# The softplus of the edge weights behind the first splits, the first query eviction ahead of the attention rows, and 13 idle products ahead of the transposes

## The chip, the cores and the metric

One NeuronCore of a Trainium2 chip runs the whole kernel in one launch. Times are device microseconds of that core. Three executions of the kernel before took 566.20, 567.21 and 567.64 us; the median, 567.21, is its time. A further execution was taken with the profiler; all rows below come from it.

## The reference

The input x is 384 x 1024 in float32, with 6144 edges among 384 nodes, each with an edge type.

- xn is the layer norm of x.
- A graph attention of 16 heads: q, k, v = xn W + b, each projected a second time; the scores get a mask that holds softplus(edge_type_weights) at each edge, minus infinity elsewhere, and on a diagonal place without an edge the softplus of type 4's weight.
- A linear-attention block on xn: q, k, v from Wqkv, elu + 1 on q and k, numerator and denominator, layer norm, a gated feed-forward, layer norm.
- x1 is the sum of x and both, and a switch layer of 8 experts on the layer norm of x1 is added to it.

Two things matter here. The softplus of the four edge-type weights is max(w, 0) + ln(1 + exp(min(w, -w))). And the second block's attention rows are num / (den + 1e-6), added to xn.

## The kernel before

The 384 tokens are three tiles of 128 rows, the 1024 features eight blocks of 128. Weights stream from memory in quarters of 128 x 1024 through a ring of four raw buffers (SP issues the loads). Each quarter is split into a high part, a copy by ScalarE (`prep`, L697, into an fp32r tile), and a low part, the difference, by VectorE (`prep`, L1030). A product then takes three passes over high and low parts, so a projection of 128 output features for all tokens is 24 matmuls of 128x384 (`feature_major`, L1664; the very first is written out by passes at L1699). It accumulates in one of two PSUM banks taken in turn. ScalarE evicts the high part of a projection (`acc_part`, L705), VectorE the low part (L1042), and only then is the bank free; TensorE waits for that before the projection after the next (`open_acc`, L1652).

The order on each engine is written out by hand, and semaphores connect them.

The head: SP loads the three x tiles, then weight quarters, bias, constants and the first edge rows. VectorE computes the statistics of each tile (L1048, L1050), GpSimd the reciprocal deviations (L559, L560), VectorE normalizes (L1069), TensorE transposes (L1693), ScalarE copies the high part out (L718) and VectorE subtracts for the low part (L1030, into the tile big). Then come eight projections for q and eight for k of the linear attention; for these ScalarE takes Exp and Relu of the bank (L731, L732), VectorE combines them (`elu_step`, L1123) and frees the bank, ScalarE makes the high part (L739), VectorE the low part.

The edge-type weights, a tile tw of 128x4, are loaded by a DMA that ScalarE issues (L709). VectorE makes -|w| (L1057, L1058), ScalarE exp, VectorE adds 1 (L1065), ScalarE ln; VectorE finishes the softplus in `edge_weights` (L1080, L1082). VectorE uses it for the value of each edge (`edge_kind`, L1095, L1097), between the first elu steps. GpSimd uses it for the diagonal (L573), adds that to a blank mask table (L576), writes the table out (L577), computes the edges' codes (L586, L588) and scatters the edges (L603). Each `piece` (L1105 to L1114) on VectorE looks for doubled edges.

In the middle: TensorE does the first query projection of the graph attention, then for each token tile the denominator (L1744) and the numerator (L1749) of the linear attention, then the other query projections. VectorE follows with the three tiles' rows (L1188 to L1190, and statistics), and after them with a loop over the eight query projections: the low part of each (`projection`, L1042), the low split of the quarter three ahead (`prep`), and a `piece` behind every second one.

Of the kernel before, what the change touches and what calls it, by code (L numbers as in the profile page):

```python
# [77 lines left out]

EARLY = 5


# [79 lines left out]
def graph_layer(nc, x, rowb, cols, consts, later, src_rows, dst_rows, src_cols, dst_cols, type_cols,  # L161
                type_weights, w_stream, w_experts, switch_w, b12, out):
    with ExitStack() as ctx:
# [27 lines left out]

        with nc.sbuf_tensor("x2_lo_c", [P, 2 * NT * N], F32R) as x2_lo_c:
            pass
        work = sb("work", [P, 2 * NT * N])
# [235 lines left out]
        def _(sp):  # L430
# [18 lines left out]
            for q in range(RING):  # L449
                load(q * P, q, None)  # L450
                if q == 1:
                    sp.dma_start(bias[:, 0:B_E], cols).then_inc(const_in, 16)
                    sp.dma_start(cst[:, P:NCONST], consts[:, P:NCONST]).then_inc(const_in, 16)
# [76 lines left out]
        def _(pool):  # L530
# [40 lines left out]
            pool.wait_ge(ident_set, 1)  # L571
            pool.wait_ge(tw_by_dve, 3)
            then(nc.gpsimd.tensor_scalar(diag[:], ident, tw[:, 3, 3:4], None, ALU.mult))  # L573
# [111 lines left out]
        def _(act):  # L685
# [22 lines left out]

            act.dma_start(tw[:, 0, :], type_weights.partition_broadcast(P)).then_inc(tw_in, 16)  # L709
            act.wait_ge(tw_by_dve, 1)  # L710
            nc.scalar.activation(tw[:, 1, :], tw[:, 1, :], ACT.Exp).then_inc(tw_by_act, 1)
            act.wait_ge(tw_by_dve, 2)
            nc.scalar.activation(tw[:, 1, :], tw[:, 1, :], ACT.Ln).then_inc(tw_by_act, 1)
            prep(0)
# [4 lines left out]
            for j in range(1, RING):  # L719
                prep(j)  # L720

            act.wait_ge(const_in, 32)
# [295 lines left out]
        def _(dve):  # L1018
# [4 lines left out]
            def then(ins):  # L1023

                ins.then_inc(dve_step, 1)
                dve.wait_ge(dve_step, step.add())
# [26 lines left out]
            turn = {q_no: RING, acc: RING, hi_no: RING}  # L1053

            nc.vector.memset(ones_r[:].bitcast(F32), 1.0).then_inc(ones_set, 1)
            dve.wait_ge(tw_in, 16)
            then(nc.vector.tensor_scalar(tw[:, 2, :], tw[:, 0, :], -1.0, None, ALU.mult))  # L1057
            nc.vector.tensor_tensor(tw[:, 1, :], tw[:, 0, :], tw[:, 2, :], ALU.min).then_inc(tw_by_dve, 1)  # L1058
            for t in range(NT + 1):
                if t < NT:  # L1060
                    dve.wait_ge(x_in[t], 16)
                    statistics(t)
                if t == 0:
                    dve.wait_ge(tw_by_act, 1)
                    nc.vector.tensor_scalar(tw[:, 1, :], tw[:, 1, :], 1.0, None, ALU.add).then_inc(tw_by_dve, 1)  # L1065
                if t:
                    u = t - 1
                    dve.wait_ge(rstd_done, u + 1)
                    nc.vector.tensor_scalar(tok[:, u, :], tok[:, u, :], mv[:, u, 0:1], rs[:, u, 1:2],  # L1069
                                            ALU.subtract, ALU.mult).then_inc(xn_done, 1)  # L1070
# [6 lines left out]
            def edge_weights():  # L1077

                dve.wait_ge(tw_by_act, 2)
                then(nc.vector.scalar_tensor_tensor(out=tw[:, 2, :], in0=tw[:, 0, :], scalar=0.0, in1=tw[:, 1, :],  # L1080
                                                    op0=ALU.max, op1=ALU.add))
                nc.vector.tensor_scalar(tw[:, 3, :], tw[:, 2, :], DH ** 0.5, None, ALU.mult).then_inc(tw_by_dve, 1)  # L1082
                dve.wait_ge(tw_by_dve, 3)

# [44 lines left out]

            edge_weights()  # L1130
            for j in range(1, RING):
                prep(j)
            dve.wait_ge(edge_in, 48)
            dve.wait_ge(const_in, 32)
# [48 lines left out]


            for t in range(NT):
                b = 2 + 3 * (t % 2)
                dve.wait_ge(num_ready, t + 1)
                then(nc.vector.tensor_scalar(den[:, 2 * t:2 * t + 1], ps[:, b + 2, 0:1], 1e-6, None, ALU.add))  # L1188
                then(nc.vector.reciprocal(den[:, 2 * t + 1:2 * t + 2], den[:, 2 * t:2 * t + 1]))
                nc.vector.scalar_tensor_tensor(out=tok[:, t, :], in0=whole(b), scalar=den[:, 2 * t + 1:2 * t + 2],  # L1190
                                               in1=tok[:, t, :], op0=ALU.mult, op1=ALU.add).then_inc(num_free, 1)
                dve.wait_ge(num_free, t + 1)
                statistics(t)
                if t < 2:
                    piece(t, (10 + t) * GROUP, late_junk)
# [21 lines left out]

            with repeat(dve, 2, {**turn, pieces: 2, edges: 2, step: 2}) as i:
                for j in range(RING):
                    projection(0, i * RING + j, j, B_Q)  # L1220
                    if j % 2:
                        piece(j // 2, i * (2 * GROUP) + (12 + j // 2) * GROUP, late_junk)
            with repeat(dve, 2, turn) as i:
# [417 lines left out]
        def _(pe):  # L1641
# [44 lines left out]
            turn = {q_no: RING, acc: RING}  # L1686

            pe.wait_ge(ident_set, 1)

# [46 lines left out]
            pe.wait_ge(tm_lo, 2 * NT)  # L1736
            pe.wait_ge(ones_set, 1)
            for t in range(NT):
# [554 lines left out]
```

## Time and profile before

| | |
|---|---|
| median of three runs | 567.21 us |
| profiled execution | 565.37 us |
| its span | 563.6 us |
| TensorE (PE) busy | 538.3 us |
| VectorE (DVE) busy | 345.9 us |
| ScalarE (ACT) busy | 237.8 us |
| GpSimd (POOL) busy | 146.7 us |

The span runs from the first to the last recorded instruction. PE is the matmul side of TensorE, PEld its weight loads. L-numbers are lines of the kernel before. In rows of a timeline, the first number is the start in us and the second the duration; the bracket gives the idle time of that engine just before and what ended it. A wait is named by the instruction that waited and, behind the arrow, the one that released it.

### The profile page before, as it was taken

Reading aid. Unit: us, or ns where it says so; the run is one execution under the profiler, and the core shown is the slowest. Engines: PE = TensorE matmul, PEld = TensorE weight load, DVE = VectorE, ACT = ScalarE, POOL = GpSimd, SP = SyncE. Lnnn points to the kernel's source line nnn. Section 1 sums busy time; section 2 is a strip of 40 time slices with the busy share of each in tenths; the row PEclk is TensorE's granted clock in tenths of the full one; section 3 lists DMA queues with packets and bytes.
Section 4 is the critical chain, followed back from the end, with each engine's and each line's share of the span. In section 5 each row is a group of like instructions: output and inputs, shape, how many; then the busy total and the mean of one; then the engine's idle time right before and its main releaser. Section 6 shows DMA issues by size and latency. Waiting matters only on the chain.

```text
span 563.6 us, 8245 instructions
## 1 busy us (share of the span) xinstructions
PE 538.3 (96%) x3011; PEld 454.0 (81%) x3011; DVE 345.9 (61%) x710; ACT 237.8 (42%) x406; POOL 146.7 (26%) x168
## 2 busy tenths in 40 slices
PE   2999999999899999999999999999999998999995
PEld 2899998899799999998899888888887786633341
DVE  4988887861976444783314387777776776331106
ACT  3655654321133432372244266676767514321110
POOL 3916666750645500000630000010100511000020
PEclk9999999999999999999999999999999999999999
DMA  7855758850063652463399312253459898199964
GB/s 294 269 163 171 194 156 238 192 136 1 0 206 114 198 179 88 137 190 109 123 239 285 117 39 74 76 122 103 115 137 346 235 372 314 63 377 411 411 246 159
DMA packets 34151, 104.29 MB, mean 185 GB/s; under 512 B 5760, under 2 KB 10080, under 8 KB 34112
## 3 DMA queue, kind: packets, MB, share of 16 engines
q1 hardware_dynamic: 28224, 89.95, 47.3%
q0 software_dynamic: 5600, 13.31, 9.3%
q8 instruction: 23, 0.38, 0.3%
q10 hardware_dynamic: 288, 0.53, 0.2%
q14 instruction: 16, 0.13, 0.1%
HBM read 96.60 MB, written 5.60 MB: 181 GB/s over the span
## 4 chain that ended last, share of the span: by engine, by line
PE 92%; DVE 4%; DMA 1%; issue 1%; ACT 1%; ACTq 0%; DVEq 0%
PE ps L1664 44%; PE ps L2064 9%; PE ps L1896 6%; PE ps L1781 6%; PE ps L1678 6%; PE ps L1856 3%; PE ps L1846 3%; PE ps L1749 2%; PE ps L1729 2%; PE ps L1819 2%; PE ps L1865 2%; PE ps L2007 2%; PE ps L2109 1%; DMA tw<-in_type_weights 1%; PE ps L2141 1%
## 5 line engine op out<-in xcount | busy, mean ns | idle before, releaser
L1664 PE MATMUL ps<-big,wsp 128*128 128x384 f32 x1392 | 248.1, 336 | 1.9 <-DVE big L1042 1.6
L1664 PEld LDWEIGHTS ps<-big,wsp 128*128 128x128 f32 x1392 | 240.6, 188 | 4.3 <-issue 4.0
L1030 DVE TENSOR_TENSOR wsp<-raw,wsp 128x1024 fp32r<-128x1024 f32 (+1 forms) x86 | 104.7, 1228 | 48.1 <-ACT wsp L697 36.0
L697 ACT ACTIVATE wsp<-raw 128x1024 fp32r<-128x1024 f32 x76 | 79.3, 1054 | 33.0 <-PE ps L1678 12.2
L603 POOL DMA_INDIRECT edge_table<-ef,eidx x48 | 54.4, 1133 | 33.2 <-DMA edge_table<-ef,eidx 19.0
L705 ACT ACTIVATE big<-ps,bias 128x384 f32 (+1 forms) x32 | 18.6, 582 | 94.2 <-PE ps L1664 79.4
L1042 DVE SCALAR_TENSOR_TENSOR big<-ps,bias,big 128x384 f32 (+1 forms) x32 | 19.7, 617 | 41.9 <-ACT big L705 41.9
L2064 PE MATMUL ps<-blocks 128*64 128x512 f32 x160 | 36.0, 597 | 1.4 <-issue 1.4
L844 ACT ACTIVATE work<-work,snm 128x384 f32<-128x384 f32 x48 | 28.9, 604 | 19.9 <-DVE snm L1299 19.9
L1781 PE MATMUL ps<-wsp,big 128*128 128x512 f32 x144 | 32.8, 390 | 0.0
L1678 PE MATMUL ps<-wsp,big 128*128 128x512 f32 x144 | 32.8, 390 | 0.0
L1781 PEld LDWEIGHTS ps<-wsp,big 128*128 128x128 f32 x144 | 27.0, 188 | 5.6
L1678 PEld LDWEIGHTS ps<-wsp,big 128*128 128x128 f32 x144 | 27.0, 188 | 5.6
L2064 PEld LDWEIGHTS ps<-blocks 128*64 128x64 f32 x160 | 10.9, 137 | 21.8 <-issue 21.5
L1293 DVE CUSTOM_DVE_ANT_0 work<-ps,maskb 128x384 f32<-128x384 f32 x48 | 24.1, 553 | 3.9 <-issue 3.9
L559 POOL TENSOR_SCALAR rs<-mv 128x1 f32<-128x1 f32 x12 | 6.2, 519 | 69.5 <-DVE mv L1050 45.5
L640 POOL DMA_DIRECT2D tok<-rowbuf x3 | 2.8, 934 | 76.7 <-ACT tok L862 76.7
L1105 DVE SCALAR_TENSOR_TENSOR work<-codes,ef,maskb 128x384 f32<-128x384 int32 (+2 forms) x48 | 20.6, 479 | 0.0
L852 ACT ACTIVATE probs_t<-ps 128x1152 f32<-128x1152 f32 x16 | 18.0, 1122 | 3.8 <-PE ps L1846 3.8
L1846 PE MATMUL ps<-cst,work 128*128 128x128 f32 x144 | 18.4, 273 | 0.1
L1896 PE MATMUL ps<-wsp,big 128*128 128x512 f32 x72 | 17.3, 394 | 0.8 <-DVE smx L1293 0.8
L1305 DVE TENSOR_SCALAR work<-work,sinv 128x384 f32<-128x384 f32 x48 | 17.3, 418 | 0.6
(261 smaller groups left out, 698.9 us busy)
## 6 DMA issues: line engine op xcount, KB each, us to landing
raw<-in_w_stream SPq DMA_DIRECT2D x85, 512.0 KB, 4.3
blocks<-in_w_experts SPq DMA_DIRECT2D x64, 512.0 KB, 9.3
rowbuf<-in_rowb POOLq DMA_DIRECT2D x6, 512.0 KB, 7.0
raw_x<-in_w_stream SPq DMA_DIRECT2D x4, 512.0 KB, 4.8
slot_y<-rowbuf POOLq DMA_DIRECT2D x7, 256.0 KB, 5.7
tok<-in_x SPq DMA_DIRECT2D x3, 512.0 KB, 6.5
edges_a<-in_src_rows SPq DMA_DIRECT2D x8, 192.0 KB, 4.4
edges_a<-in_dst_rows SPq DMA_DIRECT2D x8, 192.0 KB, 5.5
```

The lines of the kernel that those rows point to most:

```text
L603: pool.indirect_dma_start(out=table, out_offset=bass.IndirectOffsetOnAxis(ap=eidx[:, c:c + 1], axis=0), in_=ef[:, 3, c:c + 1], in_offset=N ...
L697: nc.scalar.activation(w_split(slot if into is None else into, 0), raw[:, slot, :], ACT.Copy)\
L844: nc.scalar.activation(probs[:, s, t, :], probs[:, s, t, :], ACT.Exp, bias=snm[:, s, t:t + 1], scale=DH ** -0.5, accum_out=ssum[:, s, t:t ...
L1030: return nc.vector.tensor_tensor(dst, value, hi.bitcast(F32), ALU.subtract)
L1105: ins = nc.vector.scalar_tensor_tensor(out=into[k], in0=codes[buf][:, k * P:N], scalar=ef[:, 0, bass.ds(c + k, 1)], in1=maskb[:, k, k * P: ...
L1293: ins = nc.vector.tensor_tensor_reduce(out=probs[:, s, t, :], in0=ps[:, 2 + 3 * s + t, 0:N], in1=maskb[:, t, :], scale=1.0, scalar=3.0 * N ...
L1664: ins = nc.tensor.matmul(ps[:, bank, 0:N], w_split(slot, a)[:, k * P:(k + 1) * P], moving[:, b, k, :], start=(k == 0 and n == 0), stop=(k ...
L1678: ins = nc.tensor.matmul(ps[:, banks + t, :], stationary[:, b, k, t * P:(t + 1) * P], wsp[:, a, slot, kk * HALF:(kk + 1) * HALF], start=(k ...
L1781: ins = nc.tensor.matmul(ps[:, v_bank(group) + t, :].rearrange("p (c n) -> p c n", n=P), feat[3][:, b, k, t * P:(t + 1) * P], v_chunk_of(a ...
L1846: ins = nc.tensor.transpose(ps[:, b + mt, t * P:(t + 1) * P], probs[:, s, t, mt * P:(mt + 1) * P], ident)
L1896: ins = nc.tensor.matmul(ps[:, 2 + 3 * h + t, :], feat[0][:, b, k, t * P:(t + 1) * P], split_of(slot_of(Q_WO + h * RING + j), a)[:, kk * H ...
L2064: ins = nc.tensor.matmul(ps[s * SLOT:(s + 1) * SLOT, bank, :], stationary(k, s), rows[s][:, kk * HALF:(kk + 1) * HALF], start=(first and k ...
```

## The change

- The tw load goes from ScalarE's queue to SP's, behind the first two weight quarters and ahead of bias and constants.
- VectorE's first two tw operations move behind the low parts of the transposed input. The addition of 1 goes; ln takes it as its bias. `edge_weights` moves behind the splits of quarters 1 to 3.
- ScalarE's exp and ln move behind its splits of quarters 1 to 3. GpSimd's wait counts accordingly.
- VectorE's low part of the first query projection, and the split that goes with it, move ahead of the three attention rows. The first loop over query projections is unrolled for that.
- VectorE zeroes a 128x512 tile first of all, and TensorE multiplies it with itself 13 times ahead of the transposes; the result is overwritten.

```diff
+IDLE = 13
@@ graph_layer
+        with nc.sbuf_tensor("idle", [P, HALF], F32R) as idle:
+            pass
@@ sync
                 if q == 1:
+                    sp.dma_start(tw[:, 0, :], type_weights.partition_broadcast(P)).then_inc(tw_in, 16)
                     sp.dma_start(bias[:, 0:B_E], cols).then_inc(const_in, 16)
@@ gpsimd
-            pool.wait_ge(tw_by_dve, 3)
+            pool.wait_ge(tw_by_dve, 2)
@@ scalar
-            act.dma_start(tw[:, 0, :], type_weights.partition_broadcast(P)).then_inc(tw_in, 16)
-            act.wait_ge(tw_by_dve, 1)
-            nc.scalar.activation(tw[:, 1, :], tw[:, 1, :], ACT.Exp).then_inc(tw_by_act, 1)
-            act.wait_ge(tw_by_dve, 2)
-            nc.scalar.activation(tw[:, 1, :], tw[:, 1, :], ACT.Ln).then_inc(tw_by_act, 1)
             prep(0)
...
             for j in range(1, RING):
                 prep(j)
+            act.wait_ge(tw_by_dve, 1)
+            nc.scalar.activation(tw[:, 1, :], tw[:, 1, :], ACT.Exp).then_inc(tw_by_act, 1)
+            act.wait_ge(tw_by_act, 1)
+            nc.scalar.activation(tw[:, 1, :], tw[:, 1, :], ACT.Ln, bias=1.0).then_inc(tw_by_act, 1)
@@ vector
+            nc.vector.memset(idle[:].bitcast(F32), 0.0).then_inc(ones_set, 1)
             nc.vector.memset(ones_r[:].bitcast(F32), 1.0).then_inc(ones_set, 1)
-            dve.wait_ge(tw_in, 16)
-            then(nc.vector.tensor_scalar(tw[:, 2, :], tw[:, 0, :], -1.0, None, ALU.mult))
-            nc.vector.tensor_tensor(tw[:, 1, :], tw[:, 0, :], tw[:, 2, :], ALU.min).then_inc(tw_by_dve, 1)
...
-                if t == 0:
-                    dve.wait_ge(tw_by_act, 1)
-                    nc.vector.tensor_scalar(tw[:, 1, :], tw[:, 1, :], 1.0, None, ALU.add).then_inc(tw_by_dve, 1)
...
-            edge_weights()
+            dve.wait_ge(tw_in, 16)
+            then(nc.vector.tensor_scalar(tw[:, 2, :], tw[:, 0, :], -1.0, None, ALU.mult))
+            nc.vector.tensor_tensor(tw[:, 1, :], tw[:, 0, :], tw[:, 2, :], ALU.min).then_inc(tw_by_dve, 1)
             for j in range(1, RING):
                 prep(j)
+            edge_weights()
...
+            acc_part(feat[1][:, 1, 0, :], feat[1][:, 0, 0, :], everyone, bias[:, B_Q:B_Q + 1])
+            prep(3 % RING)
+
             for t in range(NT):
                 b = 2 + 3 * (t % 2)
                 dve.wait_ge(num_ready, t + 1)
...
-            with repeat(dve, 2, {**turn, pieces: 2, edges: 2, step: 2}) as i:
-                for j in range(RING):
-                    projection(0, i * RING + j, j, B_Q)
-                    if j % 2:
-                        piece(j // 2, i * (2 * GROUP) + (12 + j // 2) * GROUP, late_junk)
+            for j in range(RING):
+                if j:
+                    projection(0, j, j, B_Q)
+                if j % 2:
+                    piece(j // 2, (12 + j // 2) * GROUP, late_junk)
+            for j in range(RING):
+                projection(0, RING + j, j, B_Q)
+                if j % 2:
+                    piece(j // 2, (14 + j // 2) * GROUP, late_junk)
@@ tensor
+            pe.wait_ge(ones_set, 1)
+            for _ in range(IDLE):
+                nc.tensor.matmul(ps[:, 0, :], idle[:, 0:P], idle[:], start=True, stop=True)
+
             pe.wait_ge(ident_set, 1)
```

## Rows read from the trace of the kernel before

**Rows 1.** The page: busy time of the engines, and the chain's shares by engine.
```profile
PE 538.3 (96%) x3011; PEld 454.0 (81%) x3011; DVE 345.9 (61%) x710; ACT 237.8 (42%) x406; POOL 146.7 (26%) x168
...
PE 92%; DVE 4%; DMA 1%; issue 1%; ACT 1%; ACTq 0%; DVEq 0%
```
**Rows 2.** TensorE's waits: us in total, times, longest.
```profile
PE ps L1693 <- DVE tok L1069: 10.6, 1, 10.6
PE ps L1664 <- DVE big L1042: 1.6, 1, 1.6
...
PE ps L1699 <- ACT big L718: 1.2, 1, 1.2
```
**Rows 3.** Windows: length, busy (count) by engine, PEclk, DMA share, GB/s.
```profile
10.59:16.00 5.41, 5.23 (x24) 4.58 (x24) 4.61 (x7) 2.89 (x4) 4.52 (x8) 1.00 1.00 366
...
30.10:152.30 122.20, 122.20 (x648) 114.07 (x648) 93.36 (x184) 49.81 (x76) 64.49 (x59) 1.00 0.52 142
```
**Rows 4.** The chain of waits at its start: start, duration, what.
```profile
0.81 5.66 DMA tw<-in_type_weights
```
**Rows 5.** Tile tok, first 20 us: its loads (ns, starts) and their landing.
```profile
L432 SPq DMA_DIRECT2D tok<-in_x x3: 388/416/424, 0.8 to 1.7; - x3
...
DMA to landing us min/median/max: 5.5/6.5/7.3
```
**Rows 6.** Timeline, 6.5 to 14 us.
```profile
6.50 0.17 DVE L1057 TENSOR_SCALAR tw<-tw 128x4 f32<-128x4 f32 x1 [5.56 <-DMA tw<-in_type_weights]
...
7.12 1.28 ACT L713 ACT_TABLE_LOAD   x1
...
8.22 0.12 DVE L1065 TENSOR_SCALAR tw<-tw 128x4 f32<-128x4 f32 x1
...
8.41 0.20 ACT L713 ACTIVATE tw<-tw 128x4 f32<-128x4 f32 x1
...
13.33 0.81 DVE L1069 TENSOR_SCALAR tok<-tok,mv,rs 128x1024 f32<-128x1024 f32 x1 [0.77 <-POOL rs L560]
```
**Rows 7.** Transposes at 11 and 246 us (ns min/median/max), and the chain's 128x512 products.
```profile
L1693 PE MATMUL ps<-cst,tok x5: 420/422/446, 10.6 to 11.5; 128*128 128x128 f32 x5
...
L1767 PE MATMUL ps<-cst,tok x24: 270/273/273, 245.5 to 248.0; 128*128 128x128 f32 x24
...
84.45 32.68 PE ps L1678 x144
```
**Rows 8.** Timeline, 20 to 32 us.
```profile
20.94 2.52 POOL L573 TENSOR_SCALAR diag<-cst,tw 128x128 f32<-128x128 f32 x1
...
24.05 0.56 DVE L1123 SCALAR_TENSOR_TENSOR work<-work,row_buf 128x384 f32<-128x384 f32 x1 [0.30 <-ACT row_buf L732]
...
26.63 0.84 POOL L586 TENSOR_TENSOR row_buf<-edges_a,width 128x384 int32<-128x384 int32 x1
...
26.80 0.74 DVE L1097 TENSOR_TENSOR ef<-ef 128x48 f32<-128x48 f32 x1
...
28.89 1.07 DVE L1123 SCALAR_TENSOR_TENSOR work<-work,row_buf 128x384 f32<-128x384 f32 x1
...
29.88 2.03 DVE L1030 TENSOR_TENSOR wsp<-raw,wsp 128x1024 fp32r<-128x1024 f32 x1
...
30.10 2.18 PE L1664 MATMUL ps<-big,wsp 128*128 128x384 f32 x11 [0.27 <-DVE work L1123]
```
**Rows 9.** Line L1095 over the whole span: ns min/median/max.
```profile
L1095 DVE TENSOR_SCALAR ef<-ei,tw x5: 235/247/1029, 25.8 to 32.8; 128x48 f32<-128x48 int32 x5
```
**Rows 10.** Timeline, 133 to 155 us.
```profile
133.98 0.58 ACT L705 ACTIVATE big<-ps,bias 128x384 f32 x1 [3.82 <-PE ps L1664]
...
138.61 0.16 DVE L1188 TENSOR_SCALAR den<-ps 128x1 f32<-128x1 f32 x1 [7.85 <-PE ps L1749]
...
153.16 0.62 DVE L1042 SCALAR_TENSOR_TENSOR big<-ps,bias,big 128x384 f32 x1 [0.24 <-ACT big L705]
...
153.92 18.27 PE L1664 MATMUL ps<-big,wsp 128*128 128x384 f32 x104 [1.62 <-DVE big L1042]
```

More of the change, by code:

```diff
@@ L1082, in edge_weights @@
                 nc.vector.tensor_scalar(tw[:, 3, :], tw[:, 2, :], DH ** 0.5, None, ALU.mult).then_inc(tw_by_dve, 1)
-                dve.wait_ge(tw_by_dve, 3)
+                dve.wait_ge(tw_by_dve, 2)
             def edge_start():
@@ L1736, in _ @@
             pe.wait_ge(tm_lo, 2 * NT)
-            pe.wait_ge(ones_set, 1)
+            pe.wait_ge(ones_set, 2)
             for t in range(NT):
```

## The prediction

> **What bounds the kernel now.** I read the busy shares and the chain of waits first. TensorE is busy for 538.3 of the span of 563.6 us and carries 92% of the chain [rows 1], so a change pays only where TensorE stands still, or where it removes TensorE work, and this one removes none. Next I read TensorE's waits [rows 2]: 10.6 us ahead of the first transpose, 1.2 behind the last, and 1.6 for DVE L1042; a fourth, 0.27 for L1123 at 30.10, is in [rows 8]. From 30.10 to 152.30 TensorE is busy for 122.20 of 122.20 us [rows 3], and from 153.92 to 246 it has no wait either: what is won at the head is kept there, and I look at two places, the first 30 us and 152 us.
>
> **The head, up to the first product.** The chain begins with the edge-type weights' DMA, 0.81 to 6.47, because VectorE's first instructions wait for it [rows 4]. The first input tile is issued at 0.80 and takes 5.5 us, the least of the three, so it is there at 6.3 [rows 5]. Statistics start at 6.78, behind L1057 (6.50, 0.17) and L1058 [rows 6]. With the tw work moved away they start at 6.3: minus 0.47. L1065 (0.12, at 8.22) also goes: about minus 0.05. I take 0.5 us for every later step up to the third normalized tile (now 13.33 plus 0.81, then about 13.6). The other two tiles (6.5 and 7.3 us from issues at about 1.2 and 1.7, landing at 7.7 and 9.0 [rows 5]) are just in time. The tw DMA, formerly beside these loads, is now behind two weight loads; I give nothing for that, and at most 0.3 us.
>
> The 13 idle products. A 128x512 product takes 32.68 / 144 = 0.227 us at TensorE's upper level [rows 7]; at half the clock 0.454, so 13 take 3.0 to 5.9 us. They wait for one VectorE memset near 0.9; I allow 0.5 us for it, so they end by 7.3, before the first transpose at about 10.1: they hold up nothing. What they can bring: the transposes last 0.42 us each in the first group, and 0.273 from 245.5 to 248.0, where 24 start 0.109 apart [rows 7]. Those are the lower (1.2 GHz) and upper (2.4 GHz) levels, though the granted clock of the stretch of the slow ones reads 1.00 [rows 3]. If the upper level holds until the transposes, the last group of 8 takes 7 x 0.109 + 0.273 = 1.04 us from 13.65 and ends at 14.7 instead of 15.94; if not, only the 0.5 us of VectorE comes through. So TensorE could start L1699 0.5 us earlier (lower level) or 1.2 us earlier (upper). Together with the 0.27 us wait at 30.1, TensorE alone could be 0.8 to 1.5 us earlier at 30.1.
>
> **What is late next.** VectorE, on the way to L1123 of the second projection, which ends at 29.96 and releases TensorE at 30.10 [rows 8]. VectorE is full from 14.06 on. Its instructions to that point: earlier by 0.5 (third tile); L1057 and L1058 come in behind the splits, 0.17 + 0.16 and a wait between, plus 0.4; the 0.30 us idle before the first L1123 [rows 8] goes if ScalarE is 0.3 earlier, minus 0.3; the three preps no longer run beside GpSimd's L573, at most minus 0.1. Sum: 0.5 us earlier. Edge weights (L1080, L1082) only change places with the preps. TensorE needs the second quarter's split at about 20.3; it now comes at 18.5 + 1.25 = 19.75, so that is covered, by half a microsecond.
>
> Who waits for the moved edge weights is GpSimd: L573 starts at 20.94 and lasts 2.52 [rows 8], to 23.46. After the change it starts at about 23.0. Beside no prep its price lies between the 0.2 us of a 128x128 memset and those 2.52; I take 0.5, since it ended 0.4 after the last prep, so GpSimd is about where it was. That matters: its next operations stop VectorE's. L1095 takes 0.25 us as a median and 1.03 once [rows 9], and L1097, as small, takes 0.74 from 26.80 and ends with GpSimd's L586 (26.63 to 27.47) [rows 8].
> The Trainium skill (SBUF — State Buffer, "Who interferes with whom") has VectorE and GpSimd share one port pair as an exclusive lock that the first to start keeps for its whole instruction. The trace agrees with L1097's end; by it a shift of a few tenths could swap who blocks whom, which the open-gate and slower cases below price from rows.
>
> ScalarE. The exp, the ln and their loads move from before the first split to behind the fourth. The earlier ones were under the DMA wait. Now: the preps end at about 18.7 (now 19.8; 19.3 at the lower level); exp 0.20, a load 1.28, ln 0.20 [rows 6]: free at 20.5 to 21.1, and the first projection is ready at 20.4 to 21.0. Then the load of 1.28 that is there now. This assumes that the load ahead of the first Copy serves the exp too, which no row shows: the bounds are no further load and one more, 1.28. I take none, because Copy and Identity run behind both kinds of load without another.
> The Trainium skill (ScalarE: Activation LUTs, "What ACT_TABLE_LOAD costs") adds a drain of about 1.38 us to each switch of 1.28. In the trace the ln starts at 8.41 behind a load begun at 7.12, so the row shows no drain [rows 6]; with it the head's gain would be gone.
>
> A second gate stands at 34.3: the next L1123 ended at 33.9, and TensorE needed it 4.18 us after 30.1, at 34.28. With 0.14 us from there to TensorE, VectorE had 0.24 us to spare. To keep 0.5 us, L1123 must be 0.26 earlier here, which the sum above gives; to keep 1.5 it would have to be 1.26 earlier. Head: minus 0.5 us.
>
> SP issues one small DMA more, 0.4 to 0.7 us, ahead of bias, constants, weight quarters 2 and 3 and the first edge rows. The engines are full from 6 to 15 us, so the landing hardly moves, and the third quarter was there 2 us before its split. Free, at most 0.2.
>
> **The query projection.** ScalarE evicts the high part of the first query projection at 133.98 [rows 10]. VectorE gets to the low part only at 153.16, behind three rows of linear attention, and TensorE, done with the second projection at 152.32, waits for this bank until 153.92. VectorE was idle for 7.85 us up to 138.61 [rows 10]. The eviction (0.62) and prep (1.22) fit: 134.6 to 136.8. Then the bank and the fourth split are there and TensorE goes on at 152.3. What is late next: the second projection's eviction, still behind the third row, ends at 153.8, and TensorE needs it at 156.5; the next split, behind ScalarE's prep of 153.02, ends at 155.3 and is needed at 160.7. Both are covered by over 2 us. SP's weight load behind the fourth split moves forward with it, and so do the edge pieces queued behind that load, which only helps. Unrolling two turns of a loop adds no work. Price on the path: none. Gain 1.62 us, bounds 1.3 (some new stall beside GpSimd) and 1.62.
>
> **Sum.** 0.5 + 1.62 = 2.1 us. The profiled execution took 565.37, with 1.8 us around its span, so it would be 563.3. The median of the three runs shown is 567.21 and stands 1.8 above the profiled one; the forecast in those terms is 567.2 - 2.1 = 565.1.
>
> **The rivals.**
> A, the gates open. GpSimd's code steps (0.84 and 1.02) miss VectorE's small operations, which then take 0.2 instead of 0.7 to 1.0, and TensorE's own 1.5 us come through: 1.5 + 1.6 = 3.1 earlier, 564.1. For it: GpSimd's work shifts by some tenths against VectorE's. Against: the second gate, and that it needs the upper clock level across 3 us without a product; without that, 0.8 + 1.6 = 2.4.
> B, ScalarE late. With a further load it is free at 18.7 + 2 x 1.28 + 2 x 0.20 = 21.7 and its last load ends at 23.0, as now (22.9); the head gives 0 and the query projection 1.6: 565.6. For it: nothing shows what the first Copy loads. Against: the trace loads a table once per change of function. By the Trainium skill's drain (ScalarE: Activation LUTs, "What ACT_TABLE_LOAD costs"), an estimate, ScalarE would be later still, by some 2.8 us for the two switches.
> C, no gain at 152. The wait for the bank is replaced by one for a split: 566.7. Against: the split is due 2 us early.
> D, slower. GpSimd's table building, pushed behind the edge weights, now runs against the first elu steps. Its operations up to 30.8 (L573 0.5, three L576 of 0.64, the DMA's 0.83, 0.84, 1.02, 0.90 and 1.20) sum to 7.2 us, and stop VectorE for some 3.1 now (its operations against their usual times: L1123 1.07 for 0.56, L1030 2.03 for 1.22, L1097 0.74 for 0.25 [rows 8], two L1095 0.7 and 1.0 for 0.25). If each stops an operation on the way to the gates, 4.1 us come on top, less the 0.5 won: the head loses 3.6, and 3.6 - 1.6 is 2.0 slower, 569.2. It decides from where L1123 ends later than 29.96 + 1.62 = 31.6. Against: the L576 adds hardly slow the VectorE operations beside them now.
>
> **Chances.** Forecast 0.53 (its own range 564.4 to 565.8), A 0.18, B 0.14, C 0.09, D 0.06. A measurement here tells about 0.3%, 1.7 us, from no change. Faster by more: most of the forecast (0.47), A, a third of B: 0.70. Slower: D, 0.05. Same: 0.25. The three runs spread over 1.4 us, and I add half of that to the range: from A less that (563.2) to C (566.7).
>
> **What would show it.** VectorE's statistics at 6.3; the transposes at 0.11 or 0.21 us apart; L1123 of the second projection ending at 29.5; L1664 running on at 29.6; no wait for L1042 at 152, and an L1042 at about 134 ahead of the first L1188. The forecast is wrong if that L1123 ends later than 30, if ScalarE has two loads between its fourth prep and its first elu beside the ln's, or if TensorE stands over 0.5 us behind the second query projection.

## The result and the profile after

The changed kernel takes 561.95 us as the median of three runs (561.86, 561.95, 562.81), against 567.21 before (566.2 to 567.64): a ratio of 0.9916, 95% interval 0.9895 to 0.9938, so it is 5.3 us or 0.8% faster. The forecast was 565.1 with a range of 563.2 to 566.7. The sign was right, the size was not: the time lies 1.2 us below the range, and below the 564.1 of the open-gate rival.

The profiled execution took 561.95 us with a span of 560.2, against 565.37 and 563.6 before. So the two profiles differ by 3.4 us, and the medians by 5.3. Both numbers are accounted for below.

The page, in the order of [rows 1]:

```profile
PE 543.1 (97%) x3024; PEld 456.9 (82%) x3024; DVE 346.5 (62%) x710; ACT 237.8 (42%) x406; POOL 148.9 (27%) x168
```

TensorE's 3024 products are 13 more than before, and its busy time has grown by 4.8 us, which is roughly the idle products ahead of the transposes (5.13). VectorE and ScalarE do what they did; GpSimd's busy time is 2.2 us longer.

TensorE's waits, the view of [rows 2] (us in total, times, longest):

```profile
PE ps L1705 <- DVE tok L1067: 2.8, 3, 1.3
```

The 10.6 us ahead of the first transpose is now 1.5 ahead of the idle products, 1.3 between them and the transposes, and 1.5 in two waits between the three groups of transposes. The wait for the query projection's low part, 1.6 us before, has gone from the list. The wait for VectorE's L1121 (L1123 before) has grown from 0.27 to 0.56.

The input tile, as in [rows 5], with the transposes that read it:

```profile
L1705 PE MATMUL ps<-cst,tok x24: 272/273/329, 8.0 to 12.5; 128*128 128x128 f32 x24
...
DMA to landing us min/median/max: 3.4/4.2/6.1
```

This is the line that the forecast had not counted on. The same three loads of 512 KB, issued from 0.8 to 1.7 us on the same queue, land 3.4, 4.2 and 6.1 us after their issue; before it was 5.5, 6.5 and 7.3.

The timeline at the head and behind the first query projection, the view of [rows 6, 8, 10] (start, duration, engine, line, operation, in brackets the idle time ahead and what ended it):

```profile
0.81 1.28 ACT L701 ACT_TABLE_LOAD   x1 [0.81 <-PEq L2298]
...
1.52 5.13 PE L1698 MATMUL ps<-idle 128*128 128x512 f32 x13 [1.52 <-DVE ones_r L1059]
...
4.25 1.29 DVE L1051 BATCH_NORM_STATS2 stats<-tok 128x6 f32<-128x512 f32 x2 [2.77 <-DMA tok<-in_x]
...
8.00 1.06 PE L1705 MATMUL ps<-cst,tok 128*128 128x128 f32 x8 [1.34 <-DVE tok L1067]
...
10.79 0.81 DVE L1067 TENSOR_SCALAR tok<-tok,mv,rs 128x1024 f32<-128x1024 f32 x1 [0.77 <-POOL rs L564]
...
13.96 4.40 PE L1711 MATMUL ps<-big,wsp 128*128 128x384 f32 x24 [1.21 <-ACT big L717]
...
16.73 0.20 ACT L721 ACTIVATE tw<-tw 128x4 f32<-128x4 f32 x1
...
16.95 1.28 ACT L723 ACT_TABLE_LOAD   x1
...
18.25 0.21 ACT L723 ACTIVATE tw<-tw 128x4 f32<-128x4 f32 x1
18.47 1.28 ACT L734 ACT_TABLE_LOAD   x1
...
20.91 0.66 POOL L577 TENSOR_SCALAR diag<-cst,tw 128x128 f32<-128x128 f32 x1 [2.71 <-DVE tw L1080]
...
25.68 1.01 POOL L592 TENSOR_TENSOR codes<-row_buf,edges_a 128x384 int32<-128x384 int32 x1
25.70 1.40 DVE L1121 SCALAR_TENSOR_TENSOR work<-work,row_buf 128x384 f32<-128x384 f32 x1
...
27.24 13.08 PE L1672 MATMUL ps<-big,wsp 128*128 128x384 f32 x72 [0.56 <-DVE work L1121]
...
31.73 8.45 PEld L1672 LDWEIGHTS ps<-big,wsp 128*128 128x128 f32 x49 [0.38 <-DVE work L1121]
...
132.07 0.62 DVE L1045 SCALAR_TENSOR_TENSOR big<-ps,bias,big 128x384 fp32r<-128x384 f32 x1 [3.84 <-ACT big L709]
133.02 1.23 DVE L1033 TENSOR_TENSOR wsp<-raw,wsp 128x1024 fp32r<-128x1024 f32 x1 [0.33 <-ACT wsp L701]
...
136.09 0.16 DVE L1192 TENSOR_SCALAR den<-ps 128x1 f32<-128x1 f32 x1 [1.83 <-PE ps L1761]
```

Read beside the rows of before: statistics start at 4.25 instead of 6.78, the third tile is normalized at 10.79 instead of 13.33, and the second projection's L1121 ends at 25.70 + 1.40 = 27.10 instead of 29.96 [rows 6, 8]. TensorE starts the first product 3.15 us earlier than before (13.96 against 17.11), but then it stands twice at a gate of VectorE, an L1121 that has to free the bank: 0.56 us at 27.24 and 0.38 at 31.73 (the profile puts this one down to its weight loads), from where it runs on. Before, it ran through from 30.10 and began the same group of products at 34.28. So of 3.15 us 2.55 come through. The rows at 132 and 133 show the eviction and the split where the forecast put them, ahead of the linear attention's first row at 136.09.

The chain of waits, its TensorE pieces at the places that matter:

```profile
0.80 3.43 DMA tok<-in_x
...
31.73 50.19 PE ps L1672 x288
...
141.38 4.21 PE ps L1761 x18
145.59 95.71 PE ps L1672 x552
...
463.43 2.75 PE ps L1908 x12
...
486.52 7.02 PE ps L2076 x32
```

The chain now begins with the input tile, not with the edge-type weights [rows 4]. The last numerator starts at 141.38 (143.91 before: 2.53 earlier), and the 552 products behind it run without a break to 145.59 + 95.71 = 241.30 (245.69 before: 4.39 earlier). The difference, 4.39 - 2.53 = 1.86, belongs to the query projection. Then something is given back: from the end of the 12 products at 466.18 to the start of the 32 at 486.52 it is 20.34 us. Before, the same stretch went from 470.55 to 489.91, 19.36. That is 0.98 us lost, and 4.39 - 0.98 = 3.4 is the difference of the spans.

What happened there is in the windows of that stretch, the routing stage, in which TensorE has many small products and waits (length, busy time and count by engine, PEclk, DMA share, GB/s), after and then before:

```profile
466.00:472.00 6.00, 4.12 (x64) 3.05 (x63) 5.42 (x23) 1.47 (x5) 1.35 (x2) 1.00 0.91 323
472.00:478.00 6.00, 5.75 (x21) 4.76 (x22) 4.86 (x17) 2.14 (x8) 0.00 (x0) 0.72 0.83 334
```

```profile
472.00:478.00 6.00, 3.91 (x35) 3.04 (x36) 5.67 (x23) 2.54 (x8) 1.34 (x2) 1.00 1.00 380
```

In the changed kernel's profile the granted clock fell to 0.72 in the mean of one window, behind one in which TensorE had been busy for 4.12 of 6.00 us, with 64 small products. Before's profile has no such fall, though the stage is the same there and only comes 4.4 us later: in the 6 us from the end of the 12 products (470.55 before, 466.18 after) TensorE is busy for 4.10 us with 65 products in both.

**The two sizes of the gain.** Beside the experiments before ran 41 more times: median 566.39. Of these 23 had a granted clock, meant over the execution, of 0.997 or more, with a median of 565.64, and 18 lay at 0.992 to 0.996, with 567.06. So one kernel's executions fall into two groups, whose medians are 1.4 us apart. Before's profile (565.37, 0.998) is of the upper clock; the median shown ahead of the forecast is, by its time, of the lower. The changed kernel ran 8 times in all: 561.04 to 564.13, median 562.4. The pooled gain is thus 4.0 us. At a high clock on both sides it is 565.64 - 561.1 = 4.5, and at a lower one on both 567.06 - 562.8 = 4.3; the two traces show 4.4 at 241 us. The pooled gain is smaller because only 2 of the changed kernel's 8 executions had the upper clock, against 23 of 41. All of these lie in the interval of the first medians (3.5 to 6.0 us), whose 5.3 is in its upper part.

### The profile page after: what moved, and what is told of

Its sections match the earlier page's. It is cut to its first block, busy times and chain, and to the rows that moved or that the text cites. A ratio compares the mean times of both kernels' runs of the same rounds, so it can differ in the third digit from the quotient of the medians.

```text
span 560.2 us, 8205 instructions
## 1 busy us (share of the span) xinstructions
PE 543.1 (97%) x3024; PEld 456.9 (82%) x3024; DVE 346.5 (62%) x710; ACT 237.8 (42%) x406; POOL 148.9 (27%) x168
## 4 chain that ended last, share of the span: by engine, by line
PE 87%; DVE 6%; DMA 4%; issue 1%; POOL 0%; ACT 0%; DVEq 0%; POOLq 0%
PE ps L1672 43%; PE ps L2076 6%; PE ps L1908 6%; PE ps L1686 6%; PE ps L1793 6%; PE ps L1868 3%; PE ps L1858 3%; PE ps L1761 2%; PE ps L2019 2%; PE ps L1741 2%; PE ps L1831 2%; PE ps L1877 2%; DMA slot_y<-row_buf 1%; DVE wsp L1033 1%; DMA slot_y<-maskb 1%
## 5 line engine op out<-in xcount | busy, mean ns | idle before, releaser
L607 POOL DMA_INDIRECT edge_table<-ef,eidx x48 | 56.7, 1181 | 31.7 <-DMA edge_table<-ef,eidx 14.1
L1045 DVE SCALAR_TENSOR_TENSOR big<-ps,bias,big 128x384 fp32r<-128x384 f32 (+1 forms) x32 | 19.7, 617 | 44.9 <-ACT big L709 44.9
```

What stands on the lines that cost most here:

```text
L607: pool.indirect_dma_start(out=table, out_offset=bass.IndirectOffsetOnAxis(ap=eidx[:, c:c + 1], axis=0), in_=ef[:, 3, c:c + 1], in_offset=N ...
```

## The experiments

Theory: the gain of the head comes from the edge-type weights' DMA (128 pieces of 16 bytes), which no longer flies beside the input's loads; the query projection's eviction gives 1.6 to 1.8; the idle products give nothing. Main rival: the idle products or the edge work's new place on the compute engines made the head faster. Each experiment is timed beside the kernel before; a ratio is to before.

**The weights' DMA back at ScalarE's start, all else as changed.**

```
-                    sp.dma_start(tw[:, 0, :], type_weights.partition_broadcast(P)).then_inc(tw_in, 16)
...
+            act.dma_start(tw[:, 0, :], type_weights.partition_broadcast(P)).then_inc(tw_in, 16)
             prep(0)
```

> The changed kernel with one thing put back: the DMA of the edge-type weights is issued by ScalarE at 0.8 us, beside the loads of x, as before. Theory A (that small DMA beside the x loads is what made the first x tile land at 6.3 instead of 4.2 us): the first tile lands at about 6.3 us again, the first transpose starts at about 10.0 instead of 8.0, the third linear-attention projection at about 29.2 instead of 27.2, and the kernel is 2.0 us slower than the changed one (span about 562.2). Rival (the landing differs from run to run, or another part of the change made it early): tile at 4.2 to 4.3 us, same time as the changed kernel within 0.3 us.

Measured: 564.41 us, ratio 0.9971 (0.9953 to 0.9989). Its tile tok, the landing alone:

```profile
DMA to landing us min/median/max: 5.5/6.4/7.2
```

and its chain, where TensorE runs on:

```profile
33.71 50.34 PE ps L1672 x288
```

The landings are those of before to 0.1 us, though every compute instruction is the changed kernel's. The first tile took 5.5 us in all three profiles with this DMA at ScalarE's start (before, this one and the kernel with the eviction alone) and 3.2 to 3.4 in the nine with no small DMA there, so this is no scatter. TensorE runs on 1.98 us later than after (33.71 against 31.73), and the median is 2.0 above that of the changed kernel in its eight runs, although five of this kernel's nine executions also had a granted clock of only 0.986 to 0.989, so the trace is the better measure. The DMA's place is the head's gain, all but 0.6 us. The windows say the same of the DMA engines, before, here and in the changed kernel:

```profile
2.50:5.50 3.00, 0.00 (x0) 0.00 (x0) 0.00 (x0) 0.04 (x1) 0.00 (x0) 1.00 0.57 178
```

```profile
2.50:5.50 3.00, 3.00 (x8) 2.32 (x7) 0.00 (x0) 0.04 (x1) 0.00 (x0) 1.00 0.60 170
```

```profile
2.50:5.50 3.00, 3.00 (x8) 2.31 (x7) 1.25 (x2) 0.00 (x0) 0.00 (x0) 1.00 1.00 391
```

With the small DMA in flight they moved 178 and 170 GB/s and were busy for 0.57 and 0.60 of the time, without it 391 at 1.00. By this count they were not filled by small pieces but stood still for part of the time; what they waited for no trace shows.

**The same DMA on ScalarE's queue, but behind the first split.**

```
             prep(0)
+            act.dma_start(tw[:, 0, :], type_weights.partition_broadcast(P)).then_inc(tw_in, 16)
```

> The changed kernel with the DMA of the edge-type weights on ScalarE's queue, but behind ScalarE's first split, at about 10 us. Theory A (it matters that the small DMA is under way with the x loads, not which queue carries it): x lands at 4.2 us, time as the changed kernel within 0.3 us. Rival (using ScalarE's queue at all in the head costs): x lands later than 5 us, and the kernel is 1 to 2 us slower.

Measured: 562.53 us, ratio 0.9938 (0.9910 to 0.9967).

```profile
DMA to landing us min/median/max: 3.4/4.2/5.3
```

The queue is the one of before, but the DMA is issued at 8.3 us, when the last tile has landed (1.7 + 5.3 = 7.0), and the tiles are early: what counts is when the pieces fly, not who issues them. The Trainium skill (DMA: Bandwidth & Descriptors, "Issuing engines are not separate DMA queues") says that DMAs issued on several engines run on the same 16 DMA engines and interleave; the kernel above agrees, where a DMA that ScalarE issued brought SP's loads from 3.4 to 5.5 us. This kernel's profile also shows something of its own in the chain:

```profile
13.87 5.99 PE ps L1711 x24
```

The first 24 products took 5.99 us instead of 4.40, although they began at the same time (13.87): the granted clock was 0.57 from 13.5 to 17 us (1.00 in the changed kernel's profile). That profiled execution took 563.54, a microsecond above the kernel's median.

**No idle products.**

```
-            pe.wait_ge(ones_set, 1)
-            for _ in range(IDLE):
-                nc.tensor.matmul(ps[:, 0, :], idle[:, 0:P], idle[:], start=True, stop=True)
```

> The changed kernel without the 13 idle products. Theory A (VectorE's chain of splits, edge weights and the two L1121 gates is the bound at 27 and 31.7 us, so TensorE's clock level in the transposes is hidden): transposes 0.21 us apart instead of 0.11, the first product L1711 about 0.7 us later (14.6 instead of 13.96), but the products after the second gate still start at 31.7, same time within 0.3 us. Rival (the products bring their gain through): 0.5 to 0.7 us slower, gates later by as much.

Measured: 562.53 us, ratio 0.9939 (0.9920 to 0.9958), the changed kernel's time. Its transposes and the place where TensorE runs on:

```profile
L1701 PE MATMUL ps<-cst,tok x24: 272/417/474, 7.9 to 12.4; 128*128 128x128 f32 x24
```

```profile
31.72 50.22 PE ps L1672 x288
```

Most transposes ran at 0.417 us, TensorE's lower level (1.2 GHz), yet TensorE runs on from 31.72, where the changed kernel does from 31.73. Any lead that the idle products bring ends at VectorE's gates. The rival that gave them the gain is out.

**The eviction alone, on the kernel before.** The two lines that put the query projection's first `acc_part` and the fourth `prep` ahead of the attention rows, with the loop unrolled, and nothing else of the change.

```
+            acc_part(feat[1][:, 1, 0, :], feat[1][:, 0, 0, :], everyone, bias[:, B_Q:B_Q + 1])
+            prep(3 % RING)
+
             for t in range(NT):
```

> The kernel before with only the first query projection's eviction and its split moved ahead of the attention rows. Theory: the 1.62 us wait for L1042 at 152 us is gone and nothing takes its place: 1.6 us faster than before, span 562.0, first x tile still at 6.3 us. Rival (part of it is given back later): 0.5 to 1.0 faster. Separately: if the clock of TensorE falls to its lower level in the routing stage in some executions (seen at 472 to 477 us in the changed kernel, not in the profiled one of before), the profiles of these four will differ there by about 1 us, whatever the edit.

Measured: 565.42 us, ratio 0.9980 (0.9960 to 0.9999).

```profile
143.97 4.21 PE ps L1756 x18
148.18 95.71 PE ps L1671 x552
```

The last numerator is where before's was (143.91), and the products behind it end at 243.89 instead of 245.69: 1.80 us. The median shows 1.2 of it (566.59 for before beside it). This kernel's profile, too, has a fall of the clock in the routing stage, where the stretch of 19.36 us takes 20.34, and none of its ten executions had a granted clock of 0.997 or more, against 13 of the 26 of before beside them. Head 2.5 and query projection 1.8 are thus separate and add up to the 4.4 measured.

**The changed kernel once more**, beside the next four.

> The changed kernel unchanged, on the chip of the three runs beside it. Its time is expected within 0.3% of the kernel without idle products (562.5 in the first set), since those products bought nothing at the second gate; if the idle products help on average, it is 0.5 us or more faster than that.

Measured: 562.77 us, ratio 0.9937 (0.9911 to 0.9964); profiled at 561.04. The window and the chain of its routing stage:

```profile
472.00:478.00 6.00, 5.04 (x24) 4.15 (x25) 5.29 (x18) 2.38 (x9) 0.00 (x0) 1.00 0.87 352
```

```profile
485.81 7.02 PE ps L2076 x32
```

In this execution the clock did not fall, and the stretch up to the 32 products took 19.39 us (466.42 to 485.81), as before. So the 0.98 us given back in the other profile is no fixed price of the change: one program shows it in one execution and not in another. How often it is paid may depend on the change: the clock of the executions read 0.997 or more in 23 of 41 of before, but in 2 of 8 of the changed kernel, 0 of 10 with the eviction alone and 1 of 10 without the idle products. Why is open.

**The edge kinds' VectorE work behind the gates.** In the first elu loop VectorE's edge preparation and the five edge steps move back, from behind the first two passes to behind j = 1, 2 and 3.

```
-            dve.wait_ge(edge_in, 48)
...
-            edge_start()
...
-                if j == 0:
+                if j == 1:
+                    dve.wait_ge(edge_in, 48)
+                    edge_start()
...
+                if j == 2:
...
-                if j == 1:
+                if j == 3:
```

> The changed kernel with VectorE's edge preparation (edge_start and the five edge_kind) moved from before and behind the first elu step to behind the second, third and fourth. Theory (the two waits for L1121, 0.56 and 0.38 us, are made by this work in VectorE's queue): both waits vanish, the products run on from 26.6 us, every later stage 0.9 us earlier, 0.9 us faster than the changed kernel. Rival (GpSimd's code steps hit the splits instead and a new wait of the same size appears): under 0.3 us gained.

Measured: 561.62 us, ratio 0.9913 (0.9887 to 0.9939), 1.1 below the changed kernel beside it, less than either interval can tell. No wait for L1121 is left. But its window and chain:

```profile
9.00:13.00 4.00, 2.77 (x13) 2.76 (x14) 3.20 (x6) 2.73 (x3) 3.33 (x6) 0.65 0.75 288
```

```profile
15.01 4.40 PE ps L1712 x24
```

Here the 13 idle products did not hold the clock: it is 0.65 from 9 to 13 us, the transposes are slow, and the first product starts at 15.01 instead of 13.96. With the gates open TensorE's own start decides, and it was late by what the gates had cost: the last numerator starts at 141.27, as in the changed kernel (141.38). So the 1.1 us between the medians is not the gates.

**The same without the idle products.**

> The same without the idle products. Theory (with the gates open TensorE's own path is the bound, and the clock level in the transposes shows): the first product L1711 0.5 us later than with the idle products, and every later stage 0.4 to 0.6 us later. Rival (VectorE's low parts bind even then): no difference.

Measured: 561.86 us, ratio 0.9922 (0.9896 to 0.9948).

```profile
L1702 PE MATMUL ps<-cst,tok x24: 421/421/476, 7.7 to 13.4; 128*128 128x128 f32 x24
```

All transposes at the lower level, first product at 15.06: like the kernel with them. So even with the gates open the idle products as they stand (all ahead of the transposes, with 1.3 us of nothing behind them) need not help.

**Filler in the routing stage.** 15 products of 128x256 whose results nothing reads, in groups of 6, 4, 3 and 2 put where TensorE waits between small products.

```
+            def filler(n):
+                for _ in range(n):
+                    nc.tensor.matmul(ps[:, 5, 0:2 * P], tri_r[:, 0:P], tri_r, start=True, stop=True)
+
+            filler(6)
             transpose_x2(2)
+            filler(4)
...
+            filler(3)
             logits(2).then_inc(logits_ready, 1)
+            filler(2)
```

> The changed kernel with 15 products of 128x256 whose results are overwritten, placed in TensorE's queue in the gaps of the routing stage (467 to 472.5 us). Theory (TensorE stands still or has only very small products from 466 to 472.6, after which its granted clock is 0.50 for some 4 us, and that costs 1.0 to 1.4 us): the granted clock stays 1.00 through the stage and the kernel is 1 us faster than the changed one, from the first gather product on. Rival (the fall of the clock does not depend on this gap): the same dip in the profile, and the products cost 0 to 0.5 us.

Measured: 561.21 us, ratio 0.9916 (0.9886 to 0.9945), executions at 560.65 to 562.57.

```profile
466.00:472.00 6.00, 5.77 (x78) 4.73 (x77) 5.50 (x23) 1.55 (x5) 1.34 (x2) 1.00 0.98 371
472.00:478.00 6.00, 5.52 (x28) 4.59 (x28) 4.99 (x17) 2.06 (x8) 0.00 (x0) 1.00 0.73 294
```

TensorE is busy for 5.77 of the 6.00 us where it had been for 4.12, and the clock is 1.00 in both windows. That alone does not show that the filler kept it there: without filler the clock also stayed at 1.00 in the profile of the changed kernel further up (4.36 of 6.00) and in that of the kernel without idle products and with the edge work behind the gates (4.11). One of the four executions still took 562.57, with a granted clock of 0.992, so the clock fell somewhere in it, too; where is not on record.

**What in the small DMA costs.** Two kernels send a further one at ScalarE's start, on top of the changed kernel: one piece of 16 bytes, and two times 128 pieces.

```
+            act.dma_start(extra[0:1, 0:4], type_weights.partition_broadcast(1)).then_inc(extra_in, 16)
```

> The changed kernel plus one DMA on ScalarE's queue at 0.8 us that brings the four edge-type weights into one partition of a spare tile, so in one piece instead of 128. Theory N (what delays x is the number of small pieces, 128 of 16 bytes): x lands at 4.2 us as in the changed kernel. Rival Q (a second queue at work beside SP's is enough): x lands at about 6.3 us.

> The changed kernel plus two DMAs on ScalarE's queue at 0.8 us, each bringing the four weights to 128 partitions of a spare tile: the suspected cost twice, where the kernel before has it once. Theory N (each small piece costs x time): the first x tile lands at about 8.4 us, 4.2 later than in the changed kernel. Rival Q (a second queue costs once): 6.3 us as before the change.

Measured, in one execution each (562.65 and 566.70 us), the tiles' landing with the one piece and with the two times 128:

```profile
DMA to landing us min/median/max: 3.3/4.9/6.4
```

```profile
DMA to landing us min/median/max: 4.8/6.8/7.8
```

One piece does not delay the first tile (3.3), and the second by 0.7; the third's 0.3 is within the scatter of the other profiles (5.2 to 6.3). So it is the 128 pieces, not the use of a second queue, as far as one execution can tell. But the cost is not in proportion to them: 256 pieces delay the first tile less than 128 did (4.8 against 5.5) and the second and third more (6.8 against 6.4 and 7.8 against 7.2). Neither expectation held there. The second kernel's 566.70 is not all landing, either: the granted clock was 0.50 from 13.5 to 17 us and 0.64 from 17 to 23, where its first products run, and it falls in the routing stage, too.

**Gates open and the head fed.** The edge kinds later as above, 15 idle products, and 3, 1 and 4 more behind the three groups of transposes, in the time in which TensorE waits for the next tile.

```
+                for _ in range((3, 1, 4)[t]):
+                    nc.tensor.matmul(ps[:, 0, :], idle[:, 0:P], idle[:], start=True, stop=True)
```

> The edge_kinds_later kernel with 15 idle products at the start instead of 13, and 3, 1 and 4 more behind the three groups of transposes. Theory (in e6 and e7 the gain of the open gates was eaten by slow transposes, 0.21 us apart, which made L1711's equal start at 15.0 instead of 13.9): all transposes 0.11 apart, the first product at 13.9 to 14.2, no wait for L1121, and the attention rows' last numerator (141.4 in the changed kernel) at 140.4: 1.0 us faster than the changed kernel. Rival (the clock falls all the same, or the added products come late and hold up the transposes): first product at 15 or later, no gain.

Measured: 561.00 us, ratio 0.9918 (0.9895 to 0.9941). Its head and its chain:

```profile
9.00:13.00 4.00, 3.33 (x22) 2.52 (x21) 3.20 (x6) 3.23 (x4) 3.50 (x6) 1.00 0.71 273
```

```profile
13.94 4.40 PE ps L1714 x24
...
140.43 4.21 PE ps L1764 x18
144.65 95.71 PE ps L1673 x552
```

The clock is 1.00 from 9 to 13, all transposes are at the upper level, the first product starts at 13.94, and TensorE waits for no L1121. The last numerator starts at 140.43 instead of 141.38: 0.95 us, the two gates' 0.56 + 0.38.

**All of it: gates open, head fed, routing filled.**

> The same with the 15 small products in the routing stage as well. Theory (both places cost time through TensorE's clock level or VectorE's queue, independently): granted clock 1.00 from 20 us on, about 2 us faster than the changed kernel on average, 560 to 561, and the executions lie closer together. Rival (the two do not add up): no faster than with either alone.

Measured: 559.82 us, ratio 0.9898 (0.9875 to 0.9921), four executions within 559.76 to 560.27.

```profile
466.00:472.00 6.00, 5.78 (x65) 4.68 (x58) 5.62 (x24) 2.23 (x6) 1.34 (x2) 1.00 0.92 345
```

```profile
140.61 4.21 PE ps L1764 x18
...
484.79 7.02 PE ps L2090 x32
```

It is 6.2 us below before beside it (566.04), and 2.6 below the changed kernel's pooled 562.4. Its median is 1.2 below that of the same kernel without the routing filler and 1.4 below that with the routing filler alone, though the intervals overlap. The four executions had a granted clock of 0.998 to 1.000 and lie within 0.5 us; the four without the routing filler had 0.993 to 0.998, and the changed kernel's eight spread over 3.1 us. The fastest of those four took 559.43, so the filler does not make the fast case faster; it fits that it removes the slow ones. Of the 2.6 us, 0.8 are the gates (140.61 against 141.38), and the rest fits the clock's falls, whose number in the executions without a profile can't be seen.

## Why the prediction missed

**The failed step** is one sentence: the edge-type weights' DMA, "formerly beside these loads, is now behind two weight loads; I give nothing for that, and at most 0.3 us". It was worth 2.1 us at the landing (5.5 to 3.4) and 2.0 at TensorE. I had taken the 5.5 us of [rows 5] as the loads' own time and kept it. What I could have seen in the trace of before is that the DMA engines moved 178 GB/s from 2.5 to 5.5 us, with the three input loads issued and none landed, and 410 right behind (5.5 to 8.5), and that the weights' DMA was in flight up to 6.47 [rows 4], about until the rate rose. The bound of 0.3 had no row behind it; a bound from the nearest rows would have been 3 x (1 - 178/410) = 1.7 us.

**Statistics at 6.3**: they start at 4.25. Of the 2.53 us, 0.47 is the term that I forecast, the rest the landing.

**VectorE as the next limit**: held in kind. At 27.24 and 31.73 TensorE waits for L1121, for 0.94 us in all, and what comes through is VectorE's lead (2.5) and not TensorE's (3.15). But I had given the head 0.5 us as VectorE's whole lead, and that sum began at the mis-sized landing.

**The clock level in the transposes**: in the changed kernel's profile they take 0.273 us and start 0.11 apart, the upper level (2.4 GHz). It did not matter, as I had said; without the idle products TensorE runs on from 31.72. That the products would hold the level across the wait behind them is not secure: of the eight profiles with the same 13 alone, five had a lower granted clock somewhere between 9 and 17 us, as the 0.65 above.

**GpSimd**: L577 took 0.66 us where I took 0.5, between the bounds of 0.2 and 2.52. The rival in which GpSimd's blocks multiply did not happen. One did cost: L1121 took 1.40 us beside L592, which ended at 26.69, 0.41 ahead of it. The forecast had this operation at 1.07 for 0.56 and named a swap of who blocks whom only as a possibility. The Trainium skill (SBUF — State Buffer, "Who interferes with whom") lets the engine that starts first keep the shared ports for its whole instruction; the rows agree, 25.68 for L592 and 25.70 for L1121. When its neighbours moved apart in the kernel with the gates open, the wait was gone.

**ScalarE**: no further load. The one at 0.81 serves the first Copy and the exp at 16.73; the ln has its own, and the elu's follows at 18.47, as forecast. The ln starts at 18.25, 0.02 behind its load's end (16.95 + 1.28), so the drain of some 1.38 us that the Trainium skill (ScalarE: Activation LUTs, "What ACT_TABLE_LOAD costs") adds to a switch is not there in this trace either. That rival is out.

**The query projection**: forecast 1.62, measured 1.8 with the eviction alone and 1.86 between the two profiles, so above the bounds of 1.3 and 1.62. The mechanism is as forecast, and no other wait came in its place. The 0.2 more lie right behind the wait: the 528 products there took 91.76 us before (153.92 to 245.68), where at the pace of the changed kernel's unbroken 552 (95.71) they would have taken 91.55. So a stop of TensorE cost 0.2 us more than the time it stood; what makes that isn't shown.

**From the sum to the time.** With the right landing the sum would be 2.5 + 1.8 = 4.3: 561.1 in the profile's terms. The profile had 561.95, since 1.0 was given back in the routing stage. In the terms of the shown median it would be 562.9 against 561.95 measured, the rest being which executions fell into two medians of three. The forecast added 1.8 us between profile and median as if it were a constant; the 41 executions show that 1.4 of it is a difference of granted clock, and that a median of three can move by as much. The lower end of the range should by its own rule have been 564.1 - 0.7 = 563.4 and not 563.2. The half of the runs' spread by which I widened it was too little, but the range would have failed by the landing alone: 4.3 below 567.2 is 562.9, outside it.

## What to carry to other kernels

Take the time of a load in the trace as its time in that company: if the DMA engines move less than their usual rate while a many-pieced small DMA is in flight, put a price on that DMA, by the rate right behind it, and send it when no one waits for a large load. Work that is put in to keep the clock up is better placed in the gaps than ahead of them (in the head the granted clock stayed at 1.00 up to 17 us in both profiles with products in the gaps, and in three of the eight with products ahead of them alone), and what it gains can come through only once no other engine's gate stands behind. Before a median of a few runs is set against a profile, see whether the profile's granted clock is that of the other executions.

## What the runs showed of the hardware

- A broadcast of 16 bytes to 128 partitions, in flight beside three loads of 512 KB, delayed these by 2.1, 2.3 and 1.2 us when ScalarE issued it at 0.8 us (the third load scatters by 1.1 us between profiles, so its delay is rough), and not at all when ScalarE issued it at 8.3 us, behind their landing. A single piece of 16 bytes delayed the first load by nothing. Twice 128 delayed it by 1.4 only: why less than once 128 stays open, as I have one execution of it.
- The granted clock falls in the middle of a kernel, in some executions and not in others of one program: to 0.72 and 0.52 in the mean of a 6 us window of the routing stage. How busy TensorE was ahead of it does not tell the two cases apart: in nine profiles it was busy for 4.10 or 4.11 of the first 6 us with the same 65 products, and the clock fell in four of them (among them the changed kernel's) and not in five (among them before's). Such a fall cost 0.8 to 1.0 us here, as much as the two gates; in the profile with 0.52 it began earlier and cost 1.9 (21.26 us for the stretch of 19.36). The Trainium skill (TensorE: Matmul & The Clock Gate, "What's actually happening") puts what the clock's ramp costs at under 1% of a typical kernel's span. That is said of the warm-up; the fall here lies mid-kernel, and its 0.98 of 560.2 us are 0.2%, below that too, but of the size of the effects that this kernel is tuned for.
- Products whose results nothing reads cost nothing on the path where they lay in TensorE's gaps. With 15 of 128x256 in the routing stage its stretch took 19.39 and 19.37 us, and 19.36 to 19.39 in profiles without them whose clock did not fall. With 23 of 128x512 in the head the first product started at 13.94, against 13.96 with 13; the 14.21 of the other such kernel follows its third tile, which landed 0.3 us later. That such products hold the clock is likely from the four executions of the kernel with both (0.998 to 1.000, within 0.5 us), not shown beyond the noise.
